# Dropping the rule by which VectorE and TensorE never work at the same time, in an RWKV layer with an FP4-quantized feed-forward

## The chip, the cores and the metric

The kernel runs on all 8 cores of one Trainium2 chip. Each core takes one of the 8 sequences of the batch and computes it from start to end; the cores exchange nothing. The metric is the device time in microseconds of the slowest core. A core has engines with a queue of instructions each: TensorE (PE in the rows) multiplies matrices from SBUF into PSUM, VectorE (DVE) and ScalarE (ACT) compute elementwise, SyncE (SP) here only issues DMAs. An engine takes its own instructions strictly in the order in which the program lists them. Between engines, order exists only where an instruction waits on a semaphore.

## The reference

For each sequence x of 2048 rows by 1024 columns:

```python
xn  = layernorm(x)
xr, xk, xv = mixes of xn with xn shifted by one row
r, k, v = xr @ W_r.T, xk @ W_k.T, xv @ W_v.T        # 1024 x 1024 each
wkv = scan over the 2048 rows, with state (a, b), of k and v per column
s   = groupnorm_per_head(sigmoid(r) * wkv) @ W_o.T
q(.) = blockwise FP4 quantize and dequantize, 16 elements per block
h   = silu(q(xn) @ q(w_gate).T) * (q(xn) @ q(w_up).T)   # 2816 wide
g   = silu(q(h) @ q(w_down).T)
out = x + s * g
```

## The kernel before

The kernel is written by hand as one long program, in four stages that follow each other.

**Preparation** (lines 304 to 382). VectorE normalizes and quantizes the 16 row tiles of x, then the three feed-forward weights, then mixes xn with its shifted copy. No matmul runs here.

**Projection and scan** (lines 406 to 497). An outer loop over `c` takes the 8 blocks of 128 channels, an inner loop over `th` the two halves of 1024 time steps, so there are 16 steps. A step lists, in this order: 48 matmuls on line 432 (16 each for r into the PSUM tile PA, for k into PB, for v into PC); ACT's exponential of PB (line 437); VectorE's product with PC (438); ACT's exponential of PA (439); some twenty more VectorE instructions up to line 485, which read no PSUM (reciprocals, scans, products); sums with two ACT instructions between them (487 to 492); a DMA that ACT issues (493); two small VectorE copies (496, 497). Where `c` changes, the program has in front of the matmuls VectorE's fill of `ewfull` (407, 408), ACT's casts of the three new weight slices `wsl_r`, `wsl_k`, `wsl_v` (417) and VectorE's resets of the scan state (419 to 422).

**Group statistics and layout** (lines 501 to 588). A few tiny matmuls, then mostly DMAs.

**Feed-forward** (lines 597 to 657). A loop over the 16 row tiles, in each a loop over the two halves `hh` of the hidden width: 48 matmuls that alternate between gate into PA (619) and up into PB (625), silu of PA on ACT (629), VectorE's product with PB (630), the quantization of the result on VectorE (lines 267 to 294), 11 transposes into PA (634), a copy on ACT (637), 22 matmuls into PC (642). After the second half come silu of PC on ACT (647), 16 matmuls into PB (651), VectorE's product with PB (654) and its addition of x (655), and the DMA of the output.

The semaphores are set by a small tracker (`Tracker.op`, from line 74). For each instruction it knows which buffers it reads and writes, and makes it wait for the last writer of each, and for the earlier readers of what it writes. It does so between instructions of one engine too: each matmul that accumulates into a tile waits for the one before it. A wait whose value the engine has already waited for is left out (`wait_tok`, `watermark`).

Ahead of that stands a second mechanism. `set_mutex` names pairs of engines. An instruction of one engine of a pair first waits for all instructions of the other that the program has listed so far. The kernel names two pairs, VectorE with ScalarE and VectorE with TensorE:

Of the kernel before, what the change touches and what calls it, by code (L numbers as in the profile page):

```python
# [132 lines left out]
def build_nc():  # L133
    nc = bass.Bass("TRN2", target_bir_lowering=False)
    TR = Tracker()
# [46 lines left out]
    V = Eng(nc, nc.vector, sv)  # L182
    SC = Eng(nc, nc.scalar, ss)
    T = Eng(nc, nc.tensor, st_)
# [5 lines left out]
    GQ.watermark = G.watermark  # L190
    SCQ.watermark = SC.watermark
    OQ.watermark = SC.watermark
    TR.set_mutex((V, SC), (V, T))

    TPOSE = object()
    vop = lambda b, r=(), w=(): TR.op(V, b, r, w)
# [502 lines left out]
```

How the kernel before makes its waits and increments, by code:

```python
    def wait_tok(self, tok):  # L39
        sem, val = tok
        key = id(sem)
        if self.watermark.get(key, -1) >= val:
            return
        self.eng.wait_ge(sem, val)
        self.watermark[key] = val
# [45 lines left out]
    def op(self, eng, build, reads=(), writes=(), dma=False):  # L91
# [11 lines left out]
            b = self.buf(h)  # L103
            if b.wtok is not None:
                toks.append(b.wtok)
            toks.extend(b.rtoks)
        for t in toks:
            eng.wait_tok(self.launder(eng, t))
        if dma:
            s_i = eng.dma_i % len(eng.dma_sems)
            eng.dma_i += 1
            if eng.dma_cnt[s_i]:
                eng.eng.wait_ge(eng.dma_sems[s_i], eng.dma_cnt[s_i])
            instr = build()
            eng.dma_cnt[s_i] += 16
            instr.then_inc(eng.dma_sems[s_i], 16)
# [3 lines left out]
        if not dma:  # L120
            eng.n += 1
            instr.then_inc(eng.sem, 1)
            tok = (eng.sem, eng.n)
# [9 lines left out]
def build_nc():  # L133
# [73 lines left out]
    def fence():  # L207
        vals = {id(sv): V.n, id(ss): SC.n, id(st_): T.n, id(sg_): G.n}
        for Q in (SY, GQ, SCQ, OQ):
            for s_, c_ in zip(Q.dma_sems, Q.dma_cnt):
                if c_:
                    nc.vector.wait_ge(s_, c_)
                    vals[id(s_)] = c_
        nc.all_engine_barrier()
        for E in (V, SC, T, G, SY):
            E.watermark.update(vals)
# [441 lines left out]
                r=[X3])  # L658
    for Q in (SCQ, OQ):
        for s_, c_ in zip(Q.dma_sems, Q.dma_cnt):
            if c_:
                nc.sync.wait_ge(s_, c_)
    es5.close()
    esg.close()
```

## Time and profile before

| | us |
|---|---|
| median of 3 runs | 8032.93 (8032.5 to 8035.23) |
| the profiled execution | 8037.84 |
| its slowest core (core 5), span | 8036.7 |
| the other cores, spans | 8021.8 to 8035.4 |
| VectorE busy | 4440.7 (55%) |
| TensorE busy | 1859.7 (23%) |
| ScalarE busy | 244.1 (3%) |
| DMA engines, mean rate | 31 GB/s |

The span runs from the first to the last instruction of the slowest core. A share of 55% is a mean over stages in which different engines are waited for, so it does not tell by itself what bounds the kernel; the shares of VectorE and TensorE have to be read stage by stage, beside the waits.

### The profile page before, as it was taken

What the parts mean: (1) busy time and instruction counts of PE and PEld (TensorE: products, weight loads), DVE (VectorE), ACT (ScalarE), POOL (GpSimd) and SP (SyncE); (2) the same over time, 40 slices, a digit from 0 to 9 for tenths busy, and PEclk for the clock granted to TensorE, in tenths of its full rate; (3) what the DMA queues carried; (4) which work ended last, traced back from release to release, by engine and by line L of the source; (5) the groups of instructions that cost most, each with busy time, mean ns of one, the idle gap of its engine ahead of it and who ended that gap; (6) DMA issues with size and microseconds to landing.
All of it is one profiled execution on the core that took longest, in us unless ns stands there. A gap on an engine that the chain in (4) does not pass through costs nothing. (4 is left out here: it accounts for less than half of the span.)

```text
span 8036.7 us, 26935 instructions; the slowest of 8 cores (8021.8 to 8036.7 us)
## 1 busy us (share of the span) xinstructions
PE 1859.7 (23%) x3619; PEld 342.7 (4%) x3619; DVE 4440.7 (55%) x6733; ACT 244.1 (3%) x248; POOL 0.2 (0%) x4
## 2 busy tenths in 40 slices
PE   0000000000000012222222104444444444444444
PEld 0000000000000000000000000000000000000000
DVE  7775888888888855555555303333333333333333
ACT  0000000000000000000000000000000000000000
POOL 0000000000000000000000000000000000000000
DMA  1002000000000020000000241111111111111110
GB/s 31 26 24 59 26 24 24 24 24 24 30 31 23 16 46 11 11 11 11 11 3 3 70 105 53 37 38 38 39 37 37 37 37 37 37 37 37 38 38 18
DMA packets 204126, 252.95 MB, mean 31 GB/s; under 512 B 141748, under 2 KB 166324, under 8 KB 198836
## 3 DMA queue, kind: packets, MB, share of 16 engines
q1 hardware_dynamic: 180628, 198.79, 7.9%
q10 hardware_dynamic: 23328, 52.44, 1.7%
q14 instruction: 129, 1.06, 0.0%
q8 instruction: 41, 0.67, 0.0%
HBM read 173.08 MB, written 52.43 MB: 28 GB/s over the span
## 5 line engine op out<-in xcount | busy, mean ns | idle before, releaser
L432 PE MATMUL PA<-xrT,wsl_r 128*128 128x512 bf16 x256 | 149.5, 584 | 3947.2 <-DVE gt L422 3407.9
L260 DVE COPY X<-Qb 128x64 f32<-128x64 f32 (+1 forms) x3456 | 802.2, 232 | 368.4 <-DVE X L260 18.8
L285 DVE TENSOR_TENSOR X<-X,junkw 128x1024 f32<-128x1024 f32 (+1 forms) x648 | 909.3, 1403 | 68.8 <-DVE junkw L282 1.8
L630 DVE TENSOR_TENSOR X<-X,PB 128x1408 f32<-128x1408 f32 x32 | 51.9, 1621 | 1535.0 <-PE PB L625 1253.9
L282 DVE TENSOR_SCALAR junkw<-X 128x1024 f32<-128x1024 f32 (+1 forms) x648 | 506.6, 782 | 60.6 <-DVE X L285 4.1
L642 PE MATMUL PC<-wdq_sl,Qout 128*128 128x512 bf16 x704 | 411.1, 584 | 155.6 <-ACT Qout L637 55.3
L634 PE MATMUL PA<-ident,Qout 128*128 128x128 bf16 x352 | 93.0, 264 | 1394.7 <-DVE Qout L294 1346.9
L438 DVE TENSOR_TENSOR X<-X,PC 128x1024 f32<-128x1024 f32 x16 | 19.5, 1221 | 557.3 <-PE PC L432 557.3
L654 DVE TENSOR_TENSOR X<-X,PB 128x1024 f32<-128x1024 f32 x16 | 19.5, 1222 | 543.5 <-PE PB L651 543.5
L619 PE MATMUL PA<-wgT,xqT_A 128*128 128x512 bf16 (+1 forms) x384 | 216.2, 563 | 358.8 <-DMA xqT_A<-xqT_d 299.2
L619 PE MATMUL PA<-wgT,xqT_B 128*128 128x512 bf16 (+1 forms) x384 | 216.2, 563 | 62.6 <-DVE X L655 24.4
L625 PE MATMUL PB<-wuT,xqT_B 128*128 128x512 bf16 (+1 forms) x384 | 216.6, 564 | 38.2
L625 PE MATMUL PB<-wuT,xqT_A 128*128 128x512 bf16 (+1 forms) x384 | 216.6, 564 | 38.2
L432 PEld LDWEIGHTS PA<-xrT,wsl_r 128*128 128x128 bf16 x256 | 26.9, 105 | 4069.4 <-issue 4069.4
L294 DVE TENSOR_TENSOR Qout<-X 128x1024 bf16<-128x1024 f32 (+1 forms) x108 | 151.6, 1404 | 16.4 <-DVE X L260 12.9
L432 PE MATMUL PC<-xvT,wsl_v 128*128 128x512 bf16 x256 | 150.3, 587 | 35.8
L432 PE MATMUL PB<-xkT,wsl_k 128*128 128x512 bf16 x256 | 150.3, 587 | 35.8
L275 DVE TENSOR_TENSOR X<-X 128x1024 f32<-128x1024 f32 (+1 forms) x108 | 151.5, 1403 | 11.6 <-DVE X L273 0.5
L291 DVE TENSOR_TENSOR X<-X 128x1024 f32<-128x1024 f32 (+1 forms) x108 | 151.5, 1403 | 11.2
L482 DVE RECIPROCAL X<-X 128x1024 f32<-128x1024 f32 x16 | 104.9, 6553 | 1.7
L463 DVE RECIPROCAL X<-X 128x1024 f32<-128x1024 f32 x16 | 104.9, 6553 | 1.6
L442 DVE RECIPROCAL sgr<-sgr 128x1024 f32<-128x1024 f32 x16 | 104.8, 6553 | 1.6
(137 smaller groups left out, 2153.5 us busy)
## 6 DMA issues: line engine op xcount, KB each, us to landing
wdq_sl<-wdqT_d SPq DMA_DIRECT2D x32, 2816.0 KB, 9.5
out<-X ACTq DMA_DIRECT2D x16, 512.0 KB, 2.7
wnatA<-wg SPq DMA_DIRECT2D x11, 512.0 KB, 3.3
wnatB<-wg SPq DMA_DIRECT2D x11, 512.0 KB, 3.3
wgq_d<-Qout ACTq DMA_DIRECT2D x22, 256.0 KB, 2.0
wnatA<-wu SPq DMA_DIRECT2D x11, 512.0 KB, 3.3
wnatB<-wu SPq DMA_DIRECT2D x11, 512.0 KB, 3.3
wuq_d<-Qout ACTq DMA_DIRECT2D x22, 256.0 KB, 2.0
```

The source lines that it names most:

```text
L260: vop(lambda j=j: nc.vector.tensor_copy(bass.AP(dst, j, [[dw, 128], [16, nblk]]), src[:, 0:nblk]), r=[src], w=[dst])
L275: vop(lambda: nc.vector.tensor_mul(X2[:, 0:W_], X1[:, 0:W_], X1[:, 0:W_]), r=[X1], w=[X2])
L282: vop(lambda j=j: nc.vector.tensor_scalar(junkw[:, 0:W_], X2[:, 0:W_], MID2[j], DLT[j], OP.is_ge, OP.mult), r=[X2], w=[junkw])
L285: vop(lambda: nc.vector.tensor_add(X3[:, 0:W_], X3[:, 0:W_], junkw[:, 0:W_]), r=[X3, junkw], w=[X3])
L291: vop(lambda: nc.vector.tensor_mul(X3[:, 0:W_], X3[:, 0:W_], X2[:, 0:W_]), r=[X3, X2], w=[X3])
L294: vop(lambda: nc.vector.tensor_mul(out_ap, X3[:, 0:W_], X2[:, 0:W_]), r=[X3, X2], w=[out_h])
L432: nc.tensor.matmul(pst()[:, 512 * nsl:512 * (nsl + 1)], wb.ap().rearrange("p (f q) -> p f q", f=NCh)[:, fj, :], xsrc[fj][:, t0 + 512 * nsl ...
L463: vrecip(lambda: nc.vector.reciprocal(sc1(), sc1()), r=[X2], w=[X2], wd=HALF)
L482: vrecip(lambda: nc.vector.reciprocal(sc2(), sc2()), r=[X3], w=[X3], wd=HALF)
L619: nc.tensor.matmul(gate_ps()[:, a:b], xq_b[:, fj, :], wgT[fj][:, n0 + a:n0 + b], start=(fj == 0), stop=(fj == NCh - 1)),
L625: nc.tensor.matmul(up_ps()[:, a:b], xq_b[:, fj, :], wuT[fj][:, n0 + a:n0 + b], start=(fj == 0), stop=(fj == NCh - 1)),
L642: nc.tensor.matmul(down_ps()[:, a:b], Qout2[:, 128 * pj:128 * (pj + 1)], wdq_sl.ap().rearrange("p (n q) -> p n q", n=NNC // 2) [:, pj, a:b ...
```

## The change

One pair leaves the list of mutual exclusion:

```diff
@@ -190,7 +190,7 @@
     GQ.watermark = G.watermark
     SCQ.watermark = SC.watermark
     OQ.watermark = SC.watermark
-    TR.set_mutex((V, SC), (V, T))
+    TR.set_mutex((V, SC))
 
     TPOSE = object()
     vop = lambda b, r=(), w=(): TR.op(V, b, r, w)
```

VectorE and ScalarE still exclude each other. VectorE and TensorE now wait for each other only where one reads or overwrites what the other wrote or reads. No instruction is added, removed or moved; only waits of TensorE change. VectorE, ScalarE, GpSimd and SyncE have the same instructions with the same waits as before.

In the rows below, `sv`, `ss` and `st` are the semaphores that VectorE, ScalarE and TensorE count up with each instruction, `d_sy` those of SyncE's DMAs. TensorE's rows in the projection stage, from the change to a new `c` (the first three groups) through the second half of it (the last three):

```order
-L432 MATMUL PA<-xrT,wsl_r 128x512 [waits sv,ss]
+L432 MATMUL PA<-xrT,wsl_r 128x512 [waits ss]
 L432 MATMUL PA<-xrT,wsl_r 128x512 [waits st] x15
 L432 MATMUL PB<-xkT,wsl_k 128x512 [waits ss]
 L432 MATMUL PB<-xkT,wsl_k 128x512 [waits st] x15
-L432 MATMUL PC<-xvT,wsl_v 128x512 [waits ss]
+L432 MATMUL PC<-xvT,wsl_v 128x512 [waits ss,sv]
 L432 MATMUL PC<-xvT,wsl_v 128x512 [waits st] x15
-L432 MATMUL PA<-xrT,wsl_r 128x512 [waits sv,ss]
+L432 MATMUL PA<-xrT,wsl_r 128x512 [waits ss]
 L432 MATMUL PA<-xrT,wsl_r 128x512 [waits st] x15
```

The first matmul of each step no longer waits on VectorE's count. The first one into PC does, because VectorE's line 438 of the step before reads PC.

TensorE's rows in the feed-forward, at the change from one row tile to the next:

```order
 L651 MATMUL PB<-woT,nrm_B 128x512 [waits d_sy2]
 L651 MATMUL PB<-woT,nrm_B 128x512 [waits st] x15
-L619 MATMUL PA<-wgT,xqT_A 128x512 [waits sv,d_sy6]
-L619 MATMUL PA<-wgT,xqT_A 128x512 [waits st]
-L619 MATMUL PA<-wgT,xqT_A 128x384 [waits st]
-L625 MATMUL PB<-wuT,xqT_A 128x512
+L619 MATMUL PA<-wgT,xqT_A 128x512 [waits d_sy6]
+L619 MATMUL PA<-wgT,xqT_A 128x512 [waits st]
+L619 MATMUL PA<-wgT,xqT_A 128x384 [waits st]
+L625 MATMUL PB<-wuT,xqT_A 128x512 [waits sv]
```

The wait on VectorE moves back by three matmuls, from the first gate matmul to the first up matmul, which overwrites what line 654 reads.

ScalarE's rows of a step, the same before and after:

```order
L437 ACTIVATE X<-PB 128x1024 [waits sv,st]
L439 ACTIVATE sgr<-PA 128x1024 [waits sv]
L489 ACTIVATE X<-rwkvf 128x1024 [waits sv]
L492 CAST rwkvb<-rwkvf 128x1024 [waits sv,d_sc4]
L493 DMA rwkv_d<-rwkvb 128x1024 [waits ss,d_sc5]
```

Each computing one of them keeps its wait on VectorE, and only the first waits on TensorE.

## Rows read from the trace of the kernel before

**Rows 1.** Windows of the four stages: busy us (count) by engine, PEclk, DMA share, GB/s.
```profile
0.00:2918.00 2918.00, 0.00 (x0) 0.00 (x0) 2319.89 (x4290) 41.99 (x69) 0.20 (x4) 1.00 0.09 28
2918.00:4530.00 1612.00, 443.50 (x768) 79.47 (x768) 918.44 (x632) 90.06 (x88) 0.00 (x0) 1.00 0.04 11
4530.00:4830.00 300.00, 0.51 (x3) 0.26 (x3) 8.35 (x20) 8.26 (x10) 0.00 (x0) 1.00 0.48 120
4830.00:8036.00 3206.00, 1415.70 (x2848) 263.01 (x2848) 1194.06 (x1792) 103.81 (x82) 0.00 (x0) 1.00 0.10 37
```

**Rows 2.** Waits: engine and line waiting, releaser: total us, times, longest us.
```profile
PE PA L634 <- DVE Qout L294: 1346.9, 32, 43.2
DVE X L630 <- PE PB L625: 1253.9, 31, 51.4
DVE X L438 <- PE PC L432: 557.3, 16, 34.9
PE PA L432 <- DVE Bt L497: 503.5, 8, 63.2
PE PA L619 <- DVE X L655: 45.7, 15, 3.0
```

**Rows 3.** Timeline, first half's end and second half: start us, us, instruction [idle before].
```profile
2965.80 1.02 ACT L439 ACTIVATE sgr<-PA 128x1024 f32<-128x1024 f32 x1 [11.73 <-DVE X L438]
...
3026.74 0.14 DVE L497 COPY Bt<-cB 128x1 f32<-128x1 f32 x1
3026.99 0.33 ACTq L493 DMA_DIRECT2D rwkv_d<-rwkvb  x1
...
3027.14 0.58 PE L432 MATMUL PA<-xrT,wsl_r 128*128 128x512 bf16 x1 [62.76 <-DVE Bt L497]
...
3050.25 1.02 ACT L437 ACTIVATE X<-PB 128x1024 f32<-128x1024 f32 x1 [23.68 <-PE PB L432]
...
3061.75 1.22 DVE L438 TENSOR_TENSOR X<-X,PC 128x1024 f32<-128x1024 f32 x1 [34.87 <-PE PC L432]
```

**Rows 4.** Timeline at the first change of `c`.
```profile
3126.29 1.04 ACT L417 CAST wsl_r<-wslf_r 128x1024 bf16<-128x1024 f32 x1 [2.40 <-DVE ewfull L408]
...
3129.81 0.58 PE L432 MATMUL PA<-xrT,wsl_r 128*128 128x512 bf16 x1 [68.24 <-DVE gt L422]
```

**Rows 5.** Timeline at the start of the projection stage.
```profile
2922.81 1.04 ACT L417 CAST wsl_r<-wslf_r 128x1024 bf16<-128x1024 f32 x1 [2294.49 <-DMA wslf_r<-wrT]
...
2928.30 1.04 ACT L417 CAST wsl_v<-wslf_v 128x1024 bf16<-128x1024 f32 x1 [2.72 <-DMA wslf_v<-wvT]
...
2929.94 0.58 PE L432 MATMUL PA<-xrT,wsl_r 128*128 128x512 bf16 x1 [2929.94 <-DVE gt L422]
```

**Rows 6.** Timeline at one change of row tile in the feed-forward.
```profile
5201.93 0.58 PE L642 MATMUL PC<-wdq_sl,Qout 128*128 128x512 bf16 x1 [1.73 <-ACT Qout L637]
...
5217.71 2.10 PE L651 MATMUL PB<-woT,nrm_B 128*128 128x512 bf16 x3
...
5228.76 0.58 PE L651 MATMUL PB<-woT,nrm_B 128*128 128x512 bf16 x1
5229.52 1.22 DVE L654 TENSOR_TENSOR X<-X,PB 128x1024 f32<-128x1024 f32 x1 [33.97 <-PE PB L651]
5230.91 1.22 DVE L655 TENSOR_TENSOR X<-X,x_slB 128x1024 f32<-128x1024 f32 x1 [0.17 <-DVE X L654]
...
5232.39 1.32 PE L619 MATMUL PA<-wgT,xqT_A 128*128 128x512 bf16 x2 [3.05 <-DVE X L655]
5233.85 0.48 PE L619 MATMUL PA<-wgT,xqT_A 128*128 128x384 bf16 x1
5234.13 1.99 PE L625 MATMUL PB<-wuT,xqT_A 128*128 128x512 bf16 x3
```

**Rows 7.** Matmul groups, shapes apart: count | busy us, mean ns | idle before.
```profile
L642 PE MATMUL PC<-wdq_sl,Qout 128*128 128x512 bf16 x704 | 411.1, 584 | 155.6 <-ACT Qout L637 55.3
...
L634 PE MATMUL PA<-ident,Qout 128*128 128x128 bf16 x352 | 93.0, 264 | 1394.7 <-DVE Qout L294 1346.9
```

## The prediction

> **What bounds the kernel now.** I read the windows of the four stages first, then the list of waits, then the timeline at the places the waits name. In the windows [rows 1] no engine is full. The projection and scan stage takes 1612.0 us, with VectorE busy for 918.4 and TensorE for 443.5. The feed-forward takes 3206.0 us, with 1194.1 and 1415.7. In both stages the two engines' busy times nearly add up to the stage, as they must when they take turns. The preparation, 2918 us, has no matmul at all, so nothing of it can change, and the third stage has 3. What can be won is turn-taking that the data do not ask for.
>
> The list of waits [rows 2] shows the turns: VectorE's line 438 waits 557.3 us for the projection matmuls, 16 times and at most 34.9 us; TensorE's line 432 waits 503.5 us for VectorE's line 497, 8 times, which is once in each `c`. In the feed-forward the long ones are TensorE's transposes waiting for the quantized Qout (1346.9 us, 32 times) and VectorE's line 630 waiting for the up matmuls (1253.9 us, 31 times). One small one is left there: line 619 waits for line 655, 45.7 us in 15 times. Each is sorted by one question: would it be there without the mutual exclusion?
>
> **Part 1, the second half of each `c`, 8 times.** Line 432 of the second half waits for line 497, a copy of one column that no matmul reads. Its data need the wsl slices (cast long before), PA free (since line 439), PB free (since 437) and PC free (since 438). So r's first matmul can start when line 439 of the first half ends: 2965.80 + 1.02 = 2966.82 [rows 3], plus 0.26 from an engine's end to TensorE's next start, as from line 655's end (5230.91 + 1.22 = 5232.13) to 5232.39 [rows 6]. The batch of 48 takes 34.35 us from its first start (3027.14) to where line 438 could start; taken from 2967.1, it would be done by about 3001.7. VectorE comes for it near 3028, so the matmuls lie wholly beside VectorE's scan arithmetic, with some 26 us of cover left.
>
> What is late next is ScalarE. Line 437 still waits for all of VectorE up to line 497 (3026.74 + 0.14 = 3026.88), and stands in ScalarE's queue behind the DMA issue of line 493, which ends at 3026.99 + 0.33 = 3027.32. So the exponential starts between 3026.98 and 3027.45, takes 1.02 [rows 3], and line 438 starts 0.1 later, between 3028.1 and 3028.6. It started at 3061.75. The gain is 33.2 to 33.6 us, and I take 33.4: 8 x 33.4 = 267 us. The other end of this term is a gain of nothing, if something else kept TensorE back; it is a rival below.
>
> **Part 2, where `c` changes, 7 times.** ScalarE's cast of wsl_r waits for VectorE's line 408, and keeps that wait, since ScalarE and VectorE still exclude each other. So these 48 matmuls stay on the path; only their start moves. Now they wait for all three casts and five resets and start at 3129.81 [rows 4]. Afterwards r needs only its own cast, ended at 3126.29 + 1.04 = 3127.33; with 0.26 TensorE starts at 3127.6. That is 2.2 us earlier. The casts for k and v end within the next 2 us, while r alone takes a third of 34 us. 7 x 2.2 = 15 us.
>
> **Part 3, the first `c`, once.** wsl_r is cast at 2922.81 + 1.04 = 2923.85, wsl_v only at 2929.34, since its DMA lands later [rows 5]. TensorE starts at 2924.1 instead of 2929.94, and reaches v some 23 us later. 5.8 us.
>
> **Part 4, between row tiles of the feed-forward, 15 times.** The first gate matmul waits now for the end of line 655, which reads no PSUM. Afterwards the three gate matmuls into PA go straight behind the last of line 651. In the row before, the first up matmul starts 1.74 us behind the first gate matmul (5234.13 - 5232.39). With gate starting near 5229.2, up would follow at 5230.9; but it overwrites PB and waits for line 654, which ends at 5229.52 + 1.22 = 5230.74, plus 0.26: 5231.0 [rows 6]. Both are nearly level, and the up matmul moves from 5234.13 to 5231.0. From there the chain of matmuls goes on as before. 3.1 us, and 15 x 3.1 = 47 us. Bounds: 3.05, the idle time itself (45.7 in all [rows 2]), and 3.25, if only PA's order counted.
>
> **What costs nothing, and gains nothing.** Within a tile the transposes read Qout and the up product reads PB: both long waits are data, and TensorE's queue is in order, so gate and up of the second half stand behind the transposes and the 22 down matmuls of the first. The 1346.9 and 1253.9 us stay. No wait is new as a moment: VectorE's line 438 was always over before the next v matmul. VectorE, ScalarE and SyncE have the same waits. The output DMA and the weight loads come with the earlier tile starts, at 0.10 of the DMA engines [rows 1].
>
> **Sum.** 267 + 15 + 6 + 47 = 335 us, from the profiled execution's own 8037.84 us (span 8036.7), so 7703 there. The median of the runs shown is 8032.93, 4.9 lower; taken from that, 7698 us.
>
> **An unknown price.** No row of before has VectorE computing beside a matmul, since that was excluded. The nearest is ScalarE: line 437 runs while v's matmuls run, and takes 1.02 us, as line 439 does with TensorE idle [rows 3]. From it I take no slowdown. The bounds are nothing, and VectorE standing still as long as TensorE works: 8 x 34.4 = 275 us, which would eat all of part 1. The Trainium skill ("SBUF — State Buffer", section "SBUF: two separate sides") says that only the port pair shared by VectorE and GpSimd makes engines wait for each other; no row of before shows the case asked for here.
>
> **The rivals.**
>
> Contention: VectorE's scan arithmetic slows down by a quarter while the early matmuls run. It costs 275 x 0.25 = 69 us, so 7767. ScalarE's equal times speak against it. 5%.
>
> No early start: something else holds TensorE back in the second halves, and only parts 2 to 4 come: 68 us, so 7965. Against it stand the waits of r, k and v in the program's rows: `ss` of long-finished casts and exponentials, and `sv` of line 438. 2%.
>
> The clock rises: a matmul of 512 columns takes 584 ns, one of 128 takes 264 [rows 7], so 320 ns for 384 columns, 0.83 ns each. That is the lower level, 1.2 GHz, while the granted clock reads 1.00 throughout [rows 1]. If the closed pause between tiles brought the 2.4 GHz level, a 512-column matmul would lose 213 of its 584 ns. The feed-forward's 1415.7 us of matmuls would fall by some 515 us and the 8 first halves by 8 x 48 x 0.213 = 82, so 7698 - 597, about 7100. Against it: TensorE now works from 5201.93 through 5228.76 with no pause over about 0.15 us and every mean stays at 584, so a pause of 3.05 us is not what keeps it there. 2%. The Trainium skill ("TensorE: Matmul & The Clock Gate", section "Part 1: The HAM clock gate") says that sustained activity raises the clock to 2.4 GHz; by that rule these 27 us stretches would be fast already, and the trace disagrees.
>
> The slower side, the granted clock falls: with two engines at work at once on 8 cores the throttle cuts the granted clock. Of 584 ns, 427 are columns, so the matmuls on the path hold 1415.7 x 0.73 + 8 x 48 x 0.427, about 1200 us that stretch with 1/clock. At 0.75 they cost 400 us more, and the time is 8098. It turns slower below 1200/(1200 + 335) = 0.78, and the fall would have to reach the feed-forward, where hardly anything new overlaps. All windows read 1.00 [rows 1]. 1%.
>
> **How the numbers follow.** The forecast holds 90%. Its own range is small, since every term is a difference of rows: 265 to 269, 14 to 17, 5 to 6.5 and 45 to 49, so 331 to 341 off; with the run to run spread, 7688 to 7705. The range that I give is wider on the slow side for a few per cent of contention (5% is 14 us, 13% is 36) and on the fast side for handovers that I did not see: 7680 to 7735. About 2% measured is far beyond what this kernel's measurement can tell from no change, 0.2% or 16 us. Faster: forecast, contention, no early start, rising clock and most of the unnamed rest, 97.5%. Slower 1.5%, within 0.2% 1%.
>
> **What the profile after would show.** VectorE's wait of line 438 falls from 557.3 to about 8 x 32.6 + 8 x 1.4 = 272 us, at two sizes; "PE PA L432 <- DVE Bt L497" goes and an 8-fold wait on ScalarE's line 439 of about 2.7 us each (from the end of the first half's matmuls at 2964.4 in that step) comes. The projection stage shortens from 1612 to about 1324 us with VectorE's busy time still 918. Line 619 no longer waits for 655; the first up matmul of a tile trails line 654 by 0.3 us. Means of 584, 477 and 264 ns stay. The forecast is wrong if VectorE's busy time grows (contention), if line 438's short idle time is not near 1.4 us (part 1), or if the matmul means change (clock).

## The result, and the profile after

| | before | after |
|---|---|---|
| median, us | 8036.78 (8 runs) | 7699.44 (8 runs) |
| span of the profiled core, us | 8036.7 (core 5) | 7697.2 (core 1) |
| VectorE busy, us | 4440.7 | 4439.1 |
| TensorE busy, us | 1859.7 | 1854.4 |

The ratio is 0.9581, with a 95% interval of 0.957 to 0.9591: 337 us less. The engines' busy times stay nearly the same; what went is time in which one waited for its turn. The page's busy times (share of the span, count of instructions; PEld is TensorE loading weights) after the change:

```profile
PE 1854.4 (24%) x3619; PEld 344.5 (4%) x3619; DVE 4439.1 (58%) x6733; ACT 244.0 (3%) x248; POOL 0.2 (0%) x4
```

The list of waits after the change (who waits, for whom: us in total, times, longest) answers to [rows 2]:

```profile
PE PA L634 <- DVE Qout L294: 1346.2, 32, 43.2
DVE X L630 <- PE PB L625: 1205.8, 31, 51.4
DVE X L438 <- PE PC L432: 256.6, 8, 32.5
PE PA L432 <- ACT sgr L439: 20.7, 8, 2.6
DVE X L438 <- ACT X L437: 13.1, 8, 1.9
```

Three things are to be seen. VectorE's wait in line 438 has split: in 8 first halves it still waits for matmuls, 32 us each, and in 8 second halves it waits for ScalarE's exponential, 1.6 us each. The 503.5 us that TensorE waited for line 497 have become 20.7 us behind line 439. And line 630 waits 48.1 us less, while the transposes wait as long as they did.

The timeline of the first second half (start us, us, instruction, idle time before it and what ended it) answers to [rows 3]:

```profile
2962.62 0.58 PE L432 MATMUL PA<-xrT,wsl_r 128*128 128x512 bf16 x1 [2.59 <-ACT sgr L439]
...
2996.47 0.58 PE L432 MATMUL PC<-xvT,wsl_v 128*128 128x512 bf16 x1
...
3022.39 0.15 DVE L497 COPY Bt<-cB 128x1 f32<-128x1 f32 x1
3022.63 0.33 ACTq L493 DMA_DIRECT2D rwkv_d<-rwkvb  x1
3023.12 1.02 ACT L437 ACTIVATE X<-PB 128x1024 f32<-128x1024 f32 x1 [0.91 <-DVE Bt L497]
3024.39 1.22 DVE L438 TENSOR_TENSOR X<-X,PC 128x1024 f32<-128x1024 f32 x1 [1.85 <-ACT X L437]
```

The last matmul of the batch ends at 2997.05. VectorE asks for it at 3024.4, so the cover, the time by which the batch is ready before it is wanted, was 27 us.

The change of `c`, which answers to [rows 4]:

```profile
3088.90 1.04 ACT L417 CAST wsl_r<-wslf_r 128x1024 bf16<-128x1024 f32 x1 [2.39 <-DMA rwkv_d<-rwkvb]
...
3090.09 0.58 PE L432 MATMUL PA<-xrT,wsl_r 128*128 128x512 bf16 x1 [93.04 <-ACT wsl_r L417]
...
3091.97 0.06 DVE L419 MEMSET cB<- 128x1 f32 x1 [3.21 <-ACT wsl_v L417]
```

TensorE starts 0.15 us behind its own cast, and before VectorE's resets. One change of row tile, which answers to [rows 6]:

```profile
4934.78 0.58 PE L651 MATMUL PB<-woT,nrm_B 128*128 128x512 bf16 x1
4935.16 1.36 PE L619 MATMUL PA<-wgT,xqT_A 128*128 128x512 bf16 x2
4935.54 1.22 DVE L654 TENSOR_TENSOR X<-X,PB 128x1024 f32<-128x1024 f32 x1 [33.97 <-PE PB L651]
4936.67 0.48 PE L619 MATMUL PA<-wgT,xqT_A 128*128 128x384 bf16 x1 [0.15 <-PE PA L619]
4936.94 1.23 DVE L655 TENSOR_TENSOR X<-X,x_slB 128x1024 f32<-128x1024 f32 x1 [0.17 <-DVE X L654]
4936.95 0.63 PE L625 MATMUL PB<-wuT,xqT_A 128*128 128x512 bf16 x1
```

From the last matmul of line 651 to the first of line 625 it was 5.37 us, and is 2.17: 3.2 us less, 15 times 48.

### The profile page after: what moved, and what is told of

It reads as the page before. It is cut to its first block and busy times, and to the rows that moved or that the text cites. A ratio compares the mean times of both kernels' runs of the same rounds, so it can differ in the third digit from the quotient of the medians.

```text
span 7697.2 us, 26935 instructions; the slowest of 8 cores (7683.8 to 7697.2 us)
## 1 busy us (share of the span) xinstructions
PE 1854.4 (24%) x3619; PEld 344.5 (4%) x3619; DVE 4439.1 (58%) x6733; ACT 244.0 (3%) x248; POOL 0.2 (0%) x4
## 5 line engine op out<-in xcount | busy, mean ns | idle before, releaser
L634 PE MATMUL PA<-ident,Qout 128*128 128x128 bf16 x352 | 92.7, 263 | 1394.3 <-DVE Qout L294 1346.2
```

Of the source, the lines that this page charges most:

```text
L634: top(lambda pj=pj: nc.tensor.transpose(hqT_ps()[:, 128 * pj:128 * (pj + 1)], Qout[:, 128 * pj:128 * (pj + 1)], ident[:, :]), r=[Qout, ide ...
```

## The experiments

The rival to the prediction's account is that the same total is made up otherwise: a price paid by VectorE beside TensorE, hidden by a larger gain elsewhere. The first three experiments do one part of the change each; each compares with runs of the kernel before on the same chip (median 8038.41). The doubled batch ran there too. The four runs behind it ran on a chip on which the kernel before took 8043.62 us, and the last two on one on which it took 8035.15; the changed kernel's 7699.44 stands beside 8036.78. The ratios are free of these differences, while a difference in us between two chips carries up to 8.5 us of them.

**The feed-forward alone.** The exclusion is dropped in front of the feed-forward loop:

```diff
+    TR.set_mutex((V, SC))
     for i in range(NT):
         t0 = 128 * i
```

> The exclusion of VectorE and TensorE is dropped for the feed-forward loop alone. Theory (the sum of the prediction): only part 4 comes, 15 x 3.1 = 47 us, so 0.9942 of the kernel before, about 7990 us at its 8036.8. The projection stage keeps its 1612 us, the wait of line 619 for line 655 is gone. Rival (the gain sits mainly in the second halves of the projection, and the feed-forward takes its handover back elsewhere, since line 630 waits on the same chain): no change within 0.2%, 8037.

Measured: 7989.79 us, ratio 0.994 (0.9923 to 0.9956), 48.6 us less. Its projection stage waits as before:

```profile
DVE X L438 <- PE PC L432: 557.3, 16, 34.9
PE PA L432 <- DVE Bt L497: 503.4, 8, 63.2
```

Part 4 stands as predicted, and the rival of no change falls.

**The second halves alone.**

```diff
+            if th == 1:
+                TR.set_mutex((V, SC))
             for wname, pst, psum_t, xsrc in (("r", r_ps, PA, xrT), ("k", k_ps, PB, xkT),
...
+            TR.set_mutex((V, SC), (V, T))
             sop(lambda: nc.scalar.activation(ekt(), k_ps(), AF.Exp), r=[PB], w=[X0])
```

> The exclusion is dropped only while the 48 matmuls of each second half (th = 1) are listed. Theory: part 1 alone, 8 x 33.2 = 266 us, 0.967 of before, about 7771; line 438 idles 1.6 us in second halves and 34.8 in first halves. Rival (the early matmuls slow the scan arithmetic down, and the measured 337 us come from more than four parts): a gain clearly under 266 us with VectorE's busy time above 4441 us.

Measured: 7770.64 us, ratio 0.9667 (0.9653 to 0.9681), 267.8 us less. Its waits (the lines stand two or three further down) have the two new short ones of the changed kernel:

```profile
PE PA L434 <- ACT sgr L442: 20.7, 8, 2.6
DVE X L441 <- ACT X L440: 13.2, 8, 1.9
```

VectorE is busy for 4437.6 us. No price is paid.

**The first halves alone.** The same edit with `if th == 0`.

> The exclusion is dropped only while the 48 matmuls of each first half (th = 0) are listed. Theory: parts 2 and 3, 15 + 6 = 21 us, 0.9974 of before, about 8016; TensorE starts 0.25 us behind the cast of wsl_r. With the two others the parts should add up to the change: 47 + 266 + 21 = 334 us. Rival (parts overlap or hide one another): the three gains do not add up to 337 within 10 us.

Measured: 8015.3 us, ratio 0.9971 (0.996 to 0.9982), 23.1 us less. The three parts together make 48.6 + 267.8 + 23.1 = 339.5 us, beside 337.3 for the whole change. They add up, so none of them hides another.

**Twice the matmuls under the cover.** The changed kernel, with

```diff
-                for fj in range(NCh):
+                for fj in list(range(NCh)) * (1 + th):
```

> The changed kernel, in which each second half computes its r, k and v products twice, one over the other (48 more matmuls, 35.2 us, 8 times; the results are the same). Theory: in the changed kernel the matmuls of a second half start at 2962.6 and VectorE comes for them at 3024.4. Doubled they end near 3032.2, so line 438 starts at 3032.4: 8.0 us late, 8 times, 64 us, about 7763 (0.966 of before). The first 27 us of the added 35 are free. VectorE's busy time stays 4439. Rival (TensorE's work beside VectorE is not free, only cheap): VectorE's means grow and the time lies above 7790. Without the early start the added matmuls would cost 8 x 35.2 = 282 us.

Measured: 7767.23 us, ratio to before 0.9663 (0.9648 to 0.9677), 67.8 us above the changed kernel. The timeline where VectorE comes for the doubled batch:

```profile
3023.93 1.02 ACT L437 ACTIVATE X<-PB 128x1024 f32<-128x1024 f32 x1 [0.91 <-PE PC L432]
...
3032.47 0.58 PE L432 MATMUL PC<-xvT,wsl_v 128*128 128x512 bf16 x1
3033.22 1.22 DVE L438 TENSOR_TENSOR X<-X,PC 128x1024 f32<-128x1024 f32 x1 [9.89 <-PE PC L432]
```

Line 438 now waits 9.9 us instead of 1.6. Of 35.2 us of added matmuls, 27 cost nothing and 8.3 show. VectorE is busy for 4439.2 us, beside 4439.1 with half as many matmuls next to it: this is the direct test of contention between the two engines, and there is none to see.

**The other exclusion dropped too.**

```diff
-    TR.set_mutex((V, SC))
+    TR.set_mutex()
```

> The changed kernel with the other pair (VectorE, ScalarE) dropped too. Theory (turn-taking is worth the handovers that the data do not ask for): per second half the idle times before lines 490 (1.25), 496 (1.3), 441 (1.2) and most of that before 438 (1.85) go, about 4.6 us; per first half the casts start 4.5 us earlier and 441 gains 1.2, about 5.8; per row tile of the preparation about 2.5. 8 x 4.6 + 8 x 5.8 + 16 x 2.5 = 123 us, about 7576 (0.943 of before). Rival (ScalarE's instructions run beside VectorE's at a price): VectorE's means grow and less than 60 us come.

Measured: 7593.01 us, ratio 0.9439 (0.9423 to 0.9454), 106 us below the changed kernel, or 114 by the ratios, where 123 were expected. VectorE is busy for 4434.8 us, so the rival's price is not there. The first projection matmul starts at 2897.8 us, beside 2925.6 in the changed kernel: the preparation gave 28 us, not 40. The estimate of 2.5 us for each row tile was too high; 1.7 came. The projection stage, from the first fill of `ewfull` to the first sum of the statistics, takes 4131.3 - 2891.7 = 1239.6 us beside 1321.1, so 81.5 less, near the 83 expected. What stands behind it took 5 us longer on this chip.

This run shows one thing more, on part 2. The casts no longer have to wait for line 408, and the first halves stay on the path all the same:

```profile
DVE X L438 <- PE PC L432: 275.5, 8, 38.9
```

The timeline where `c` first changes has the cast behind ScalarE's own work of the step before, which needs VectorE's last products. It even starts before the fill of `ewfull`:

```profile
3048.43 1.06 ACT L489 ACTIVATE X<-rwkvf 128x1024 f32<-128x1024 f32 x1 [55.61 <-DVE rwkvf L485]
...
3050.98 1.04 ACT L417 CAST wsl_r<-wslf_r 128x1024 bf16<-128x1024 f32 x1 [0.56 <-ACT rwkvb L492]
3051.09 0.91 DVE L407 MEMSET ewfull<- 128x1024 f32 x1 [0.16 <-issue]
```

**The casts for the next `c` listed early.** On top of the last one, the loads and casts of line 417 move into a function, called for c = 0 at the start and for c + 1 in the second half:

```diff
+            if th == 1 and c + 1 < NCh:
+                load_w(c + 1)
             vop(lambda: nc.vector.tensor_scalar_add(sgr[:, :], sgr[:, :], 1.0), r=[sgr], w=[sgr])
```

> As e6, with the three casts for the next c listed in the second half of this c, behind line 439. Theory of the prediction's part 2 (first halves stay on the path only because the casts wait for VectorE): now the first halves' matmuls run beside VectorE too, 7 x 33 = 233 us more than e6, about 7343. Line 438 waits over 30 us only once. Rival (the matmuls of a first half are held back by something else, such as ScalarE's order): no gain over e6.

Measured: 7357.77 us, ratio 0.9147 (0.9134 to 0.9161). Beside the last kernel this is 235 us less, where 233 were expected. The waits (438 is line 442 here) show the long wait once, in the first `c`:

```profile
DVE X L442 <- PE PC L436: 38.3, 1, 38.3
DVE X L442 <- ACT X L441: 10.5, 8, 1.3
```

So, with the exclusion of ScalarE and VectorE gone, it was the place of the casts in ScalarE's queue that kept the first halves on the path. That is not the reason that part 2 had given, which was this exclusion. No run lists the casts early and keeps the exclusion.

**Matmuls that do not wait for their own engine.** The changed kernel, with

```diff
         for t in toks:
+            if eng is self.pe and t[0] is eng.sem:
+                continue
             eng.wait_tok(self.launder(eng, t))
...
     TR.set_mutex((V, SC))
+    TR.pe = T
```

> The changed kernel, in which a matmul does not wait for an earlier instruction of TensorE itself. Theory: starts of 512-column matmuls are 0.73 us apart only because each waits for the one before; at 1.2 GHz they go to 0.43. That takes about 8.4 x 32 off gate and up, 0.3 us x 22 x 32 off down, 0.3 x 16 x 16 off line 651, 3 x 32 off the transposes and 0.3 x 48 x 8 off the first halves: about 775 us, 6925. Rival (the clock rises, because TensorE is now busy without gaps): starts 0.22 us apart in the longer stretches, another 500 to 600 us, about 6350; the granted clock may then fall below 1.00 on a chip with 8 busy cores.

Measured: 6466.82 us, ratio 0.8043 (0.8031 to 0.8055), another 1233 us below the changed kernel. The timeline of TensorE shows why it is more than 775:

```profile
5020.27 6.62 PE L645 MATMUL PC<-wdq_sl,Qout 128*128 128x512 bf16 x22 [1.73 <-ACT Qout L640]
5026.73 3.62 PE L654 MATMUL PB<-woT,nrm_A 128*128 128x512 bf16 x16
...
5033.08 0.76 PE L628 MATMUL PB<-wuT,xqT_B 128*128 128x512 bf16 x3
5033.67 0.76 PE L622 MATMUL PA<-wgT,xqT_B 128*128 128x512 bf16 x3
```

Three matmuls, of 512, 512 and 384 columns, now take 0.594 us from start to start: 1408 columns, 2.4 each ns. That is the upper level of the clock, 2.4 GHz. The 22 down matmuls, which come after a pause of over 40 us with 11 transposes at its end, take 0.30 us each on average, since the first of them still run at the lower level: the granted clock reads 0.50 from 5020.2 to 5022 and 1.00 from 5024 on. The rival holds: the clock rises in stretches in which no matmul waits for the one before. How much of the 1233 us is the clock and how much the waits themselves, no run separates. The rival's time of 6350 was nearer than the theory's 6925. The fall of the granted clock below 1.00 that the rival named is taken up at the end. In the changed kernel the mean of 512 columns was 583 ns (584 before it), and TensorE's stretches were as long, with starts 0.73 us apart. The row after the change that answers to [rows 7]:

```profile
L642 PE MATMUL PC<-wdq_sl,Qout 128*128 128x512 bf16 x704 | 410.5, 583 | 156.3 <-ACT Qout L637 55.3 <-PE PC L642 32.5
```

**The feed-forward in another order.** On top of the early casts, the loop lists gate and up of a half tile ahead of the transposes of the half tile before (the comments are added here, and the bodies of the functions are left out):

```diff
+    for n in range(2 * NT + 1):
+        if n < 2 * NT:
+            if n % 2 == 0:
+                tile_loads(n // 2)
+            gate_up(n)          # 48 matmuls, silu of PA into a buffer G1
+        if n:
+            down(n - 1)         # transposes, copy, down; odd: silu of PC, line 651 into PC
+        if n < 2 * NT:
+            load_wd(n)          # waits for down(n - 1)
+            vop(lambda: nc.vector.tensor_mul(X0[:, 0:NHF], G1[:, 0:NHF], up_ps()),
+                r=[G1, PB], w=[X0])
+            quant(X0[:, 0:NHF], X0, NHF, Qout[:, 0:NHF], Qout)
+        if n and n % 2 == 0:
+            finish(n // 2 - 1)  # last product, addition, output DMA on SyncE
```

> As e7, and the feed-forward listed in another order: gate and up of the next half tile stand ahead of the transposes of this one, silu of gate goes to a buffer of its own, line 651 writes PC, and the last product and addition of a tile come behind the next quantization. Theory (TensorE's in-order queue, not data, keeps gate and up from running beside the quantization): a half tile takes TensorE's 4.9 + 1.8 + 16.3 + 27.2 us, and 13 more in every second, 56.7 on average instead of 98.7 in the changed kernel: 32 x 42 = 1340 us less than e7, about 6000. Rival (VectorE's 45 us per half tile and the handovers do not fit beside it, or VectorE slows down beside so many matmuls): over 6300.

Measured: 6243.75 us, ratio 0.7763 (0.7751 to 0.7774). The new order brings most of what it should, but 244 us are missing to the expected 6000. Its waits name 173 of them:

```profile
PE PA L625 <- DMA xqT_A<-xqT_d: 382.3, 8, 301.2
PE PA L625 <- DMA xqT_B<-xqT_d: 92.4, 8, 13.4
```

Without the first wait of 301.2, which every version has behind the layout stage, TensorE waits 81.1 + 92.4 us for the next tile's input. SyncE issues it behind the load of the down weights, which waits for the down matmuls, and TensorE wants it right then.

**The loads earlier.**

```diff
-            if n % 2 == 0:
-                tile_loads(n // 2)
+            if n == 0:
+                tile_loads(0)
+            if n % 2 == 1 and n // 2 + 1 < NT:
+                tile_loads(n // 2 + 1)
```

> As e9, with the three loads of the next row tile issued before, not behind, the weight load that waits for the down matmuls. In e9 TensorE waits for them at each tile, 92.4 us in 8 times on one buffer and about as much on the other. Theory: that is the whole miss of e9 against its expectation that has a name in the waits; 92 + 81 = 173 us go, about 6071. Rival (the wait for the loads only hides VectorE's quantization behind it): under 60 us.

Measured: 6061.88 us, ratio 0.7542 (0.753 to 0.7555), 182 us less, or 178 by the ratios, where 173 were expected. Both waits are gone but for the first. Of the 244 us that were missing, 62 still are; TensorE's two remaining waits for `Qout` are 33.9 us in all, and the rest is open.

**All together.** The last kernel without the matmuls' waits for their own engine.

> As e9b, and matmuls do not wait for earlier instructions of TensorE itself (as in e8). Theory: TensorE's part of a half tile falls to about 24 us and VectorE's, 45 us with no idle time, sets the pace: 32 x 45 = 1440 us of feed-forward behind 4200 us of the rest, about 5640. Rival (VectorE slows down beside a TensorE at the higher clock, or the throttle brings the clock down to where TensorE sets the pace): VectorE's means above those of before, or over 5900.

Measured: 5600.19 us, ratio 0.697 (0.6959 to 0.698). This is the fastest version, 2099 us below the changed kernel, and 40 below the 5640 expected. VectorE is busy for 79% of the span, and TensorE waits for it again:

```profile
PE 835.6 (15%) x3619; PEld 374.6 (7%) x3619; DVE 4431.9 (79%) x6733; ACT 239.9 (4%) x248; POOL 0.2 (0%) x4
```

```profile
PE PA L644 <- DVE Qout L297: 710.0, 32, 34.7
```

## Why the prediction was right

The forecast was 7698 us, the measured time is 7699.4. That the two lie 1.4 us apart is in part luck: the forecast took 335 us from the median of three runs, 8032.93, while the median of eight is 8036.78 and 337.3 went. The gain itself was forecast 2 us too small. By its steps:

**Part 1, the second halves: right.** 267 us were forecast; alone they gave 267.8. The handover was a little longer than taken: line 438 idles 1.64 us on average (13.1 / 8), not 1.4, because ScalarE's exponential starts 0.16 us behind the end of the DMA issue in front of it. The cover of 26 us was 27, and doubling the batch used it up where it should.

**Parts 2 and 3, the first halves: right in what moves, incomplete in why the rest stays.** 15 + 6 = 21 us forecast, 23.1 measured; TensorE follows its cast by 0.15 us, not 0.26. The prediction kept these matmuls on the path "since ScalarE and VectorE still exclude each other". Without that exclusion they stayed there too (275.5 us in 8 waits), and only with the casts listed earlier did 7 of the 8 long waits go. For the change itself this makes no difference, since both the exclusion and the place in the queue were left as they were.

**Part 4, the tile changes: right, near its upper bound.** 47 us forecast, 48.6 measured. The first up matmul follows line 654's end by 0.19 us, not 0.26, and with that the order behind the gate matmuls sets its start nearly as much as the wait.

**No gain inside a tile: right.** The transposes' wait is 1346.2 us as it was 1346.9, and it went down only when the order of TensorE's queue was changed.

**The unknown price of working side by side: nothing, as taken.** That had rested on one row of ScalarE. It now rests on VectorE's busy time of 4439.1 us after, 4439.2 with the doubled batch and 4431.9 in the fastest version. The Trainium skill ("SBUF — State Buffer", section "SBUF: two separate sides") has it so too, and these runs agree with it.

**The rival of the rising clock: rightly set low, with too short a reason.** Closing the pause between tiles changed nothing, the mean stays at 583 ns. But the prediction set the rule of the Trainium skill ("TensorE: Matmul & The Clock Gate", section "Part 1: The HAM clock gate") against the long stretches of the trace and found that they disagree. With the waits between matmuls gone the clock does rise, as that rule has it. The stretches that spoke against it were chains in which each matmul waited 0.15 us for the one before to end, and the runs show both levels of the clock for the same matmuls, with and without these waits. So a long chain at the lower level, taken alone, could not rule the rival out; it could only show that this pause was not what mattered.

The projection stage, from the first fill of `ewfull` to the first sum of the statistics, took 4528.4 - 2918.6 = 1609.8 us before, and takes 4241.4 - 2920.3 = 1321.1 after: 288.7 less, 288 forecast. The feed-forward's 15 tile changes gave the rest.

Two sums of the prediction do not come out, without effect on the forecast. Its lower bounds, 265 + 14 + 5 + 45, make 329 us and not 331. And its chances of the four faster cases are 90 + 5 + 2 + 2 = 99%, which with 1% for the falling clock leaves nothing for an unnamed rest, while the last line puts faster at 97.5%.

## What to carry to other kernels

A blanket exclusion between two engines costs only where the program's next instruction on the waiting engine has all its data. So go through the waits and ask of each whether it is data, queue order or rule; the first stays, though other work can be listed in front of it, the second needs another order of the program, and only the third goes with the rule. Then look for the neighbour that still keeps turns (here ScalarE) and for the cover, since a hidden batch is free only up to the time at which its reader comes. Waits of an engine for its own earlier instructions are a rule too: here they cost more than all the exclusion between TensorE and VectorE.

## What was not expected of the hardware

The granted clock can't be read alone. These are windows of the kernel without the matmuls' own waits, and last one of the feed-forward of the kernel after the change (us, PE, PEld, DVE, ACT and POOL busy, PEclk, DMA share, GB/s):

```profile
2926.40:2930.00 3.60, 3.53 (x9) 1.31 (x10) 0.00 (x0) 2.09 (x2) 0.00 (x0) 1.00 1.19 289
5020.20:5022.00 1.80, 1.73 (x5) 0.64 (x6) 0.00 (x0) 0.00 (x0) 0.00 (x0) 0.50 0.00 0
5032.50:5040.90 8.40, 8.40 (x43) 4.00 (x41) 0.64 (x1) 0.43 (x1) 0.00 (x0) 1.00 0.80 279
5048.00:5083.00 35.00, 0.00 (x0) 0.00 (x0) 30.32 (x47) 0.00 (x0) 0.00 (x0) 0.50 0.00 0
5500.00:6460.00 960.00, 286.93 (x1295) 132.63 (x1295) 555.46 (x833) 46.99 (x37) 0.00 (x0) 0.64 0.16 53
```

```profile
4530.00:7696.00 3166.00, 1411.14 (x2848) 264.16 (x2848) 1193.40 (x1792) 105.34 (x83) 0.00 (x0) 1.00 0.11 38
```

In the feed-forward of the first kernel, where the level changes again and again, short windows tell it rightly. The column reads 0.50 in a pause of TensorE and in the first matmuls behind it, and 1.00 in the stretch at 0.42 ns per column, which is 2.4 GHz. The 0.64 of the long window is a mean of both over time, pauses included, and no level of its own, so the fall below 1.00 is no throttling of the fast stretches. But in the kernels before and after the change the column reads 1.00 where matmuls cost 0.83 ns per column, which is 1.2 GHz, and so it does at the first matmuls of the projection stage here, which take about 0.4 us each. These are places ahead of the first change of level that the trace shows. There the level has to be taken from the durations of two shapes.

Each of the 8 cores reached the upper level: in the window from 5033.5 to 5040 us of its own span the column reads 1.00 on every one, with 17 to 35 matmuls in it. None of the runs shows it costing VectorE anything: its busy time was 4440.0 us there.
